# Moving the transposes ahead of the input unit, and the state's wait behind the first input products

## The diff under test

On TensorE the transposes of a turn now stand ahead of the same turn's input unit, and on VectorE the sum with x stands ahead of that unit's low part. ScalarE's order stays. On TensorE the wait for the state (step_lo) moves from ahead of all products of a turn to behind the first gate's three input products.

```diff
@@ VectorE, after each turn
                 lstm_turn(slot)
+                for kind, n in POST_AFTER[slot]:
+                    if kind == "turn":
+                        turned(n, post_ps)
                 for splits in (True, False):
                     for kind, n in PRE_AFTER[slot]:
                         if (kind in SPLITS) == splits:
...
                         if (kind in SPLITS) == splits:
-                            if kind == "turn":
-                                turned(n, post_ps)
-                            elif kind == "agg":
+                            if kind == "agg":
                                 agg_out(n, post_ps, 1)
@@ TensorE, lstm_turn
                     inputs = [part[:, chain, step * size:(step + 1) * size] for part in by_class]
-                    if step > 0:
-                        pe.wait_ge(step_lo, STEP_AT[PREV[g]])
...
                     last = product(ps, [part[:, p - 1, gt, :] for part in wih], inputs, True, step == 0)
                     if step > 0:
+                        if j == 0:
+                            pe.wait_ge(step_lo, STEP_AT[PREV[g]])
                         last = product(ps, [part[:, p - 2, gt, :] for part in whh],
@@ TensorE, after each turn
                 deg_steps(slot)
-                for kind, n in PRE_AFTER[slot]:
-                    if kind in SPLITS:
-                        pre_unit(kind, n, pre_ps, 0)
                 for kind, n in POST_AFTER[slot]:
                     if kind == "turn":
...
                             pe.wait_ge(x1_ready, n)
                         turn(n, post_ps)
-                    elif kind == "agg":
+                for kind, n in PRE_AFTER[slot]:
+                    if kind in SPLITS:
+                        pre_unit(kind, n, pre_ps, 0)
+                for kind, n in POST_AFTER[slot]:
+                    if kind == "agg":
```

More of the change, by code:

```diff
@@ L1013, in _ @@
                                 normed(n, y_post[:, :], nrm[1], post_nhi, post_nlo)
-                            else:
+                            elif kind != "turn":
                                 hid_stats(n, int(kind[-1]))
```

## What the kernel has to compute

```python
h = relu(layernorm(x))
h = relu(adj @ (h @ Wg0 + bg0))            # per batch
h = relu(adj @ (h @ Wg1 + bg1))
for p in 1..4:                             # LSTM with weights p over windows of p tokens
    last = lstm_last(Wih[p-1], Whh[p-1], bih[p-1], bhh[p-1], windows(h, p))
    h[last token of each window] = last
x = x + h
h = relu(layernorm(x))
A = adj + I; A_hat = A scaled by deg ** -0.5 on rows and columns
h = relu(batchnorm((A_hat @ h) @ W1.T + b1))   # over all batches and tokens
x = x + batchnorm(h @ W2.T + b2)
```

## Where the time went without the edit

| what | value |
|---|---|
| time, median of 3 runs | 557.73 us (556.35 to 560.5) |
| the profiled execution's own time | 555.08 us |
| its span in the profile | 552.8 us |
| TensorE busy | 508.3 us (92%) |
| VectorE busy | 417.9 us (76%) |
| ScalarE busy | 348.6 us (63%) |
| GpSimd busy | 179.9 us (33%) |
| granted TensorE clock, mean | 0.996 |
| LSTM turns, rounds 1 to 4 | about 51 to 157, 157 to 277, 277 to 390, 390 to 475 us |

### One profiled run, no edit

One profiled execution on the slowest core, in us unless ns is written; L12 is line 12 of the kernel. 1 busy time (PEld: TensorE's weight loads), 2 busy tenths in 40 slices (PEclk: granted clock), 3 DMA queues, 4 the chain that ended last, 5 costly groups with the idle time before them and its releaser, 6 DMA issues.

```text
span 552.8 us, 8009 instructions
## 1 busy us (share of the span) xinstructions
PE 508.3 (92%) x2712; PEld 429.4 (78%) x2712; DVE 417.9 (76%) x952; ACT 348.6 (63%) x676; POOL 179.9 (33%) x293
## 2 busy tenths in 40 slices
PE   7998997899998999999999999999679998798996
PEld 5787775889886889898877798998567987675565
DVE  3687787888868888686688886775876888877866
ACT  2545756647576566575776675666757777447944
POOL 4503033213302744244008540610061414245520
PEclk9999999999999999999999999999989999999999
DMA  8303000000011112020120200011810000510008
GB/s 243 102 20 97 0 1 19 21 0 21 2 37 59 38 58 76 2 77 2 57 78 20 77 28 30 2 58 66 334 39 20 20 1 20 192 38 0 2 0 304
DMA packets 17452, 31.20 MB, mean 56 GB/s; under 512 B 1498, under 2 KB 6020, under 8 KB 17284
## 3 DMA queue, kind: packets, MB, share of 16 engines
q1 hardware_dynamic: 16420, 30.17, 16.0%
q10 hardware_dynamic: 992, 0.52, 0.5%
HBM read 19.16 MB, written 11.53 MB: 56 GB/s over the span
## 4 chain that ended last, share of the span: by engine, by line
PE 47%; DVE 28%; ACT 10%; issue 8%; POOL 3%; POOLq 1%; DVEq 1%; DMA 1%; ACTq 0%
PE gate_ps L1134 9%; PE gate_ps L1136 8%; PE gate_ps L1135 8%; ACT gate L682 4%; PE pre_ps L1134 3%; PE pre_ps L1136 3%; PE pre_ps L1135 3%; PE post_ps L1134 3%; PE post_ps L1136 2%; PE post_ps L1135 2%; ACT gate L672 2%; DVE cell L965 2%; DVE cell L960 2%; DVE gate L970 2%; DVE hstep_lo L790 2%
## 5 line engine op out<-in xcount | busy, mean ns | idle before, releaser
L672 ACT ACTIVATE gate<-gate_ps,gate_bias 128x256 f32<-128x256 f32 (+2 forms) x312 | 162.6, 562 | 38.6 <-PE gate_ps L1136 36.5
L1134 PE MATMUL gate_ps<-by_class_hi,wih_hi 128*128 128x256 f32 (+2 forms) x264 | 85.9, 325 | 13.0 <-issue 10.6
L682 ACT ACTIVATE gate<-cell 128x512 f32<-128x512 f32 (+2 forms) x88 | 45.3, 515 | 70.9 <-DVE cell L960 42.8
L423 POOL TENSOR_TENSOR by_class_lo<-h,by_class_hi 128x256 fp32r<-128x256 f32 (+1 forms) x40 | 35.2, 881 | 150.5 <-ACT by_class_hi L680 150.5
L1136 PE MATMUL gate_ps<-by_class_lo,wih_hi 128*128 128x256 f32 (+2 forms) x264 | 84.0, 318 | 0.0
L1135 PE MATMUL gate_ps<-by_class_hi,wih_lo 128*128 128x256 f32 (+2 forms) x264 | 83.9, 318 | 0.0
L1134 PEld LDWEIGHTS gate_ps<-by_class_hi,wih_hi 128*128 128x128 f32 x264 | 50.2, 190 | 21.0 <-issue 13.2
L1134 PE MATMUL gate_ps<-hstep_hi,whh_hi 128*128 128x256 f32 (+2 forms) x192 | 60.3, 314 | 0.0
L1136 PE MATMUL gate_ps<-hstep_lo,whh_hi 128*128 128x256 f32 (+2 forms) x192 | 60.2, 314 | 0.0
L1135 PE MATMUL gate_ps<-hstep_hi,whh_lo 128*128 128x256 f32 (+2 forms) x192 | 60.2, 313 | 0.0
L1135 PEld LDWEIGHTS gate_ps<-by_class_hi,wih_lo 128*128 128x128 f32 x264 | 50.2, 190 | 3.6
(11 more groups left out here) (304 smaller groups left out, 1268.3 us busy)
## 6 DMA issues: line engine op xcount, KB each, us to landing
x_pre<-in_x SPq DMA_DIRECT2D x16, 256.0 KB, 2.8
x<-in_x SPq DMA_DIRECT2D x16, 256.0 KB, 2.8
z_spill<-z_ring SPq DMA_DIRECT2D x8, 512.0 KB, 2.9
z_back<-z_spill SPq DMA_DIRECT2D x8, 512.0 KB, 6.7
x_spill<-x SPq DMA_DIRECT2D x12, 256.0 KB, 2.0
x_back<-x_spill SPq DMA_DIRECT2D x1, 3072.0 KB, 11.3
out<-x_back SPq DMA_DIRECT2D x12, 256.0 KB, 2.0
x<-in_adj SPq DMA_DIRECT2D x1, 1024.0 KB, 5.6
```

Source lines behind the costliest of these rows:

```text
L423: nc.gpsimd.tensor_tensor(lo, states, f32(hi), ALU.subtract).then_inc(later_lo, 1)
L672: nc.scalar.activation(gate[:, tile_of(g), gt, 0:size], gate_ps[k % GATE_BANKS][:, 0:size], ACT.Tanh if gt == G_GATE else ACT.Sigmoid, bia ...
L682: nc.scalar.activation(gate[:, tile_of(g), G_GATE, 0:size], cell[:, tile_of(g), 0:size], ACT.Tanh)\
L1134: nc.tensor.matmul(ps, w[0], m[0], start=start, stop=False)
```

## On the chip

New time over old: 0.9961, so close to no change.

The changed kernel takes 555.39 us (median of 22 runs, 552.84 to 558.05), the kernel before 557.61 us (22 runs, 555.23 to 561.61). The ratio is 0.9961 with a 95% interval of 0.9944 to 0.9978: faster by 0.4%, 2.2 us. The profiled executions don't show the difference in their spans, 552.8 us before and 552.7 us after. TensorE's last row starts 1.50 us earlier in the changed kernel (0.29 us of this lies ahead of all that the change touches), but the last four stores then take 3.4 us to land in this execution, and 2.0 us in that of the kernel before.

What follows compares the result with a forecast made beforehand. The prediction took TensorE to bound the kernel, busy 508.3 of 552.8 us. It put the transposes' move at zero and the moved wait at 2.7 us: 557.7 - 2.7 gives 555.0 us, range 551.8 to 558.2.

Steps and rivals of the forecast that it cites:

- nine gaps without a releaser: TensorE, before a turn's first input product: 10.6 us idle, taken for the wait for the state of two turns back.
- the gain at the fourth transposes: Second round, fourth transpose: VectorE's sum ahead of it skips one 0.68 us subtraction, worth about 0.6 us.
- a new wait at the third: Third transpose loses the linear unit as cover, so TensorE waits some 0.6 to 1.0 us for VectorE's sum.
- the 0.5 us that the prediction allowed: Move of the transposes, second and third rounds: put at zero, with 0.5 us either way in each round.
- The slower outcome that it feared: Third transpose's wait and later hi parts on ScalarE push the state chain, hidden products are absorbed: 559.7 us.
- up to 4.5 us hidden: First gate's three input products run inside the nine gaps at turn heads: at most about 4.5 us.
- 60% of it kept: Some hidden time is given back at later waits for ScalarE and VectorE; 60% stays, 2.7 us.

Runs made afterwards that it cites:

- two gates ahead: Whole change, plus the second gate's three input products ahead of the state wait in turns with step above 0; 553.98 us, ratio 0.9943 to the kernel before.

## Looking back

### Why the prediction was right, and where it was right by luck

The change moved two things: a turn's transposes (with VectorE's sum with x) ahead of the turn's input unit, and TensorE's wait for the LSTM state from ahead of a turn to behind its first gate's three input products. The forecast was 555.0 us, and 555.39 us was measured.

**The main cause is the moved wait, in the first and last of four rounds.** With the wait moved alone the ratio was 0.9956, with the whole change 0.9961, and with the transposes and the sum moved alone 1.0007. With the wait moved in the first and last round alone it was 0.9965, and in the two middle rounds alone 0.9985 (0.9965 to 1.0004); these two intervals overlap, and it is the stretches of the traces, below, that put the gain in the first and last round. The mechanism was named rightly: nine gaps without a releaser, 10.6 us in total, became nine waits for hstep_lo, 7.3 us.

**Right in its sum, incomplete in its reason: the moved transposes bring nothing.** The prediction set the gain at the fourth transposes (0.6 us) against a new wait at the third (0.6 to 1.0 us). Both came, in the second and third round: the fourth lost all 1.37 us of its waiting and the third got 0.71 us. VectorE's order gave 0.6 us of the 1.37, as predicted (0.78 us were left with the sum moved alone); the rest is the 0.71 us that TensorE now waited earlier. But with VectorE's sum moved alone the third transposes kept their cover, and the ratio was still 0.9996: the next wait for the state grew from 0.79 to 1.39 us. The gain was lost in any case: with the sum moved alone, the turn that waits for this state started 34.94 us after the last linear unit of the first round, against 34.92 before, so TensorE's lead did not hasten VectorE's and ScalarE's chain. The traces even show a loss of about 0.2 us in each of the two middle rounds with the transposes moved, within the 0.5 us that the prediction allowed. The slower outcome that it feared, 559.7 us, did not come: with the transposes and the sum moved alone the kernel took 557.75 us.

**Mis-sized: how much is kept.** The prediction took up to 4.5 us hidden, 60% of it kept, 2.7 us. What is hidden was sized well: with the wait moved alone the waits for the state fell from 10.6 to 5.9 us, by 4.7. With the whole change they fell by 3.3 us only, because the moved transposes by themselves lengthen them, to 11.9 us. But from the first round to the end of the last turn TensorE gained only 0.75 us on the kernel before (1.2 us with the wait moved alone), a sixth to a quarter of 4.5. The rest came back as other waits on VectorE. In the first round the first turn on windows of three tokens waited 1.97 us instead of 1.28 for VectorE's low part of its inputs (by_class_lo): 0.69 us, all that had been hidden by then. In the second and third round an aggregate waited 0.73 us for VectorE's low part of the normalized rows (nrm_lo), where nearly no wait had been; with the wait moved in these rounds alone the second round took 85.48 us, against 85.46. Only in the first round's later part (0.3 us) and in the last round (0.8 to 0.9 us), which has no input units, was anything kept.

**Left out: TensorE's clock.** Up to the end of the last turn the traces explain 0.75 to 1.2 us, and the measured gain is 2.2 us. (Behind the last turn the changed kernel's trace gains 0.46 us more up to TensorE's last matmul, where one wait for VectorE is absent; the trace with the wait moved alone doesn't show this, and its cause is open.) What goes with the rest is the mean granted clock: 0.9876 in 55 executions of the kernel before, 0.9918 in 22 of the changed one, 0.9931 and 0.9924 in 12 each with the wait moved alone and in the first and last round alone, but 0.9879 to 0.9884 in the three kernels that leave it in these rounds. Between executions of the kernel before, 0.01 of mean clock goes with 3.1 us, and of the changed one with 2.4 us (straight lines through the points), so the 0.0042 between them are worth 1.0 to 1.3 us as an estimate. At a clock of 0.99 these lines give 556.94 us for before and 555.86 us for after, 1.1 us apart, about as the traces say. The estimate is good to some tenths of a microsecond only: the same line gives 555.95 us with the wait moved alone, but 556.58 us with it moved in the first and last round.

Why the mean clock is higher is not shown. In two of four profiles in which TensorE stood still for 2.0 us up to about 96 us, the granted clock was 0.66 between 95 and 100 us, so TensorE ran there in part at the lower of its two levels (1.2 and 2.4 GHz), and the first round took 0.4 us more. In the three profiles with the whole change, with the wait moved alone, and with it moved in the first and last round, this gap is 1.5 us and the clock stays at 1.00. That a fall follows an idle stretch is what the Trainium skill, "TensorE: Matmul & The Clock Gate", section "What's actually happening", says: an idle array goes to 1.2 GHz; the 0.66 agrees. But the length of one gap doesn't decide it: the same three profiles have a gap of 1.96 to 1.98 us some nine microseconds earlier, with no fall behind it, and with the second gate's input products ahead of the wait as well that gap was 2.68 us and the clock fell (0.78 between 90 and 95 us). That the shorter gaps cause the higher mean clock is therefore argued, not shown; at which places the clock fell in the timed executions isn't on record.

So the number was right by luck, as far as these means tell: two errors cancelled, too much kept (2.7 for about 1) and no term for the clock (1.0 to 1.3).

### What to carry to other kernels

A wait that is moved behind work which doesn't need it saves no more than the next wait on the same producer allows: look for the next two or three waits on that engine's chain, and count a hidden gap only where none follows. When a gap becomes shorter, look also for the gap that becomes longer in its place, and see in several profiles behind which of the two the clock falls. Where the spans of single executions vary more than the change is worth, compare the starts of the same instruction in both traces, round by round, and the mean granted clock of many runs.

### What was not expected of the hardware

- The clock falls after the same gap in some executions and not in others: after 2.0 us of idle TensorE near 96 us in two profiles of four, and after 1.96 to 1.98 us near 86 to 88 us in none of three. It fell near 405 to 415 in six of eight, after gaps of 2.1 or 2.8 us; it did not with the transposes moved alone, after 2.8 us, nor with two gates ahead, after 1.4 us. Behind the last turn, near 475 to 485, it fell in three of eight, in these two and with the wait moved in the middle rounds alone. At the lower clock a matmul of 512 columns in a row of them steps by 0.43 us, against 0.23 at full clock, and the stretch that holds the last round is about 1.3 us shorter when the fall comes only behind it (134.82 against 136.13 us, transposes alone against before).
- Some executions also have the clock at 0.66 to 0.76 between 50 and 55 us, ahead of the stretches compared here. It costs them 1.6 us (the matmuls on z_ring start 17.5 us after the first turn's first product, not 15.9). It lies ahead of all that the change touches, and it is a part of the mean clock too, so that some of the difference in the means may be chance. Five of the eight profiles have it, among them two of the three with a wait of 1.5 us near 96.
